# An attention's beginning reordered: normalised input in thirds, projections by need, half of the projections moved into the first four query chunks

### What is the reference?

```python
def _gn(v, G=32, eps=1e-05):
    g = v.reshape(B_, G, C_ // G, H_, W_)
    m = jnp.mean(g, axis=(2, 3, 4), keepdims=True)
    s = jnp.var(g, axis=(2, 3, 4), keepdims=True)
    return ((g - m) / jnp.sqrt(s + eps)).reshape(v.shape)

def _L1_conv_ref(x, Wq, bq, Wk, bk, Wv, bv):
    b, c, h, w = x.shape
    n = h * w
    q = _conv1x1(x, Wq, bq).reshape(b, c, n)
    k = _conv1x1(x, Wk, bk).reshape(b, c, n)
    v = _conv1x1(x, Wv, bv).reshape(b, c, n)
    scores = jnp.einsum('bci,bcj->bij', q, k)
    attn = jax.nn.softmax(scores, axis=-1)
    out = jnp.einsum('bcj,bij->bci', v, attn)
    return out.reshape(b, c, h, w)

x = x + _L0_conv_ref(_gn(x), ...)
x = x + _L1_conv_ref(_gn(x), ...)
```

### What was edited?

The normalised input is computed, copied and subtracted in three pieces of 768 columns in place of one (normalisation) and two halves (the split). Projections get an order of their own (`PROJ`): keys of chunks 0 and 1, queries of chunk 0, then the other keys, then the other queries. Four projections and six blocks of values come first; the other eight projections of batch 0 and the other values are placed behind single units of chunk 0's maxima (`AFTER_UNIT`). Chunk 0's units go stretch of keys by stretch of keys (`unit_place`), so that the first need only the first keys. The low rows of batch 0's first eight projections stay on VectorE, those of the other four go to TensorE and ScalarE, as batch 1's already did. Batch 1's twelve projections move from the stage before chunk 0 into the loops of chunks 0 to 3, three in each, all in PSUM bank 3; the maxima have two banks until unit 80, where before they had two until unit 20. ScalarE's passes for them stand between its exponentials.

```diff
@@ -74,6 +74,15 @@
 PARTS_AT = 4
 COPY_AT, TOQ_AT, BACK_AT = 9, 3, 4
+PROJ = [(0, 0, 0), (0, 0, 1), (0, 1, 0), (0, 0, 2), (0, 0, 3), (0, 0, 4), (0, 0, 5)] \
+    + [(0, 1, c) for c in range(1, NCH)] + [(1, w, c) for w in range(2) for c in range(NCH)]
+LOW_ON_DVE, IN_LEAD = 8, 12
+AFTER_UNIT = {0: "p4", 1: "v6 v7 v8 v9 v10 v11", 2: "p5", 3: "p6 v12 v13 v14 v15", 5: "p7", 6: "v16 v17", 7: "p8",
+              8: "s8 p9", 9: "s9", 10: "p10", 11: "s10", 12: "p11", 13: "s11"}
+UNIT_NEEDS = [2, 3, 4, 6, 6]
+CHUNK_NEEDS = [2, 7, 8, 9, 10, 11, 18, 19, 20, 21, 22, 23]
+THIRD_BANK_FROM = UNITS * 5 + UNITS_AHEAD
+PIECE = N // 3
 MAXU = [(0, 512), (512, 512), (1024, 512), (1536, 512), (2048, 256)]
...
+            def projected(m):
+                if m < LOW_ON_DVE:
+                    pe.wait_ge(S["proj_done"], m + 1)
+                else:
+                    pe.wait_ge(S["rest_done"], m - LOW_ON_DVE + 1)
             def project(m):
-                b, which, c = m // (2 * NCH), m // NCH % 2, m % NCH
-                if m >= 4:
-                    pe.wait_ge(S["proj_done"], m - 3)
-                if m in (0, NCH // 2):
-                    pe.wait_ge(S["g1_low"], 1 + (m > 0))
+                b, which, c = PROJ[m]
+                if m > IN_LEAD:
+                    projected(m - 1)
+                elif m >= 4:
+                    projected(m - 4)
+                pe.wait_ge(S["g1_low"], c // 2 + 1)
                 for part in range(2):
-                    last = mm(ps[0:SR, 3 + m % 4, 0:CH], split("wq" if which else "wk", b, part),
+                    last = mm(ps[0:SR, proj_bank(m), 0:CH], split("wq" if which else "wk", b, part),
                               gst1[:, CH * c:CH * c + CH], start=(part == 0), stop=(part == 1))
                 last.then_inc(S["proj_mm"], 1)
...
+                pe.wait_ge(S["g1_low"], j // 6 + 1)
...
             pe.wait_ge(S["negi"], 1)
-            for m in range(2 * NCH):
+            for m in range(4):
                 project(m)
-            for j in range(16):
+            for j in range(6):
                 values(j)
...
-            pe.wait_ge(S["proj_done"], 2 * NCH)
-            pe.wait_ge(S["zeroed"], 3)
...
             def max_scores(n, i):
                 b, c = divmod(n, NCH)
-                t, u = divmod(i, 5)
+                t, u = unit_place(n, i)
                 k = 15 * n + i
-                if k == UNITS + UNITS_AHEAD:
-                    pe.wait_ge(S["proj_done"], 2 * NCH * B)
+                if n == 0 and i % IT == 0:
+                    projected(UNIT_NEEDS[u])
+                if n and i == 0:
+                    projected(CHUNK_NEEDS[n])
+                if k == THIRD_BANK_FROM:
+                    projected(2 * NCH * B - 1)
                 if last_unit_in_bank(k) >= 0:
                     pe.wait_ge(S["a_max"], last_unit_in_bank(k) + 1)
...
                 if k == 0:
-                    pe.wait_ge(S["proj_done"], 2 * NCH * B)
+                    pe.wait_ge(S["zeroed"], 3)
+                    projected(IN_LEAD - 1)
...
-            for n in range(-1, NCH * B + 1):
+            todo = {"p": project, "s": subtract_high, "v": values}
+            for k in range(UNITS + UNITS_AHEAD):
+                max_scores(*divmod(k, UNITS))
+                for what in AFTER_UNIT.get(k, "").split():
+                    todo[what[0]](int(what[1:]))
+            for n in range(NCH * B + 1):
                 for s in range(STEPS):
                     units = [divmod(u, UNITS) for u in unit_range(n, s)]
-                    first = units[:-3] if n < 0 or len(units) > 3 else []
+                    first = units[:-3] if len(units) > 3 else []
                     for unit in first:
                         max_scores(*unit)
-                    if n < 0:
-                        for m in second_projections(s):
-                            project(m)
-                    if 0 <= n < NCH * B:
+                    if s % 2 and n < 4:
+                        subtract_high(IN_LEAD + 3 * n + s // 2)
+                    if n < NCH * B:
                         for f in range(GROUP):
                             scores(n, GROUP * s + f)
+                    if s % 2 == 0 and n < 4:
+                        project(IN_LEAD + 3 * n + s // 2)
                     for unit in units[len(first):]:
                         max_scores(*unit)
-                    if n < 0:
-                        for m in second_projections(s - 1) if s else []:
-                            subtract_high(m)
                     k = STEPS * n + s - O_LAG
                     if k % 2 and 0 < k < NK:
                         weighted_sums(k - 1)
-                    if n < 0 and s == 0:
-                        values(16)
-                        values(17)
-                    if n < 0 and s == STEPS - 1:
-                        for m in second_projections(s):
-                            subtract_high(m)
                     if s == TOQ_AT and n >= 1:
                         sums_to_queries(n - 1)
                     if s == BACK_AT and n >= 1:
...
-            act.wait_ge(S["g1_ready"], 1)
-            for f in range(2):
-                r = slice(N // 2 * f, N // 2 * f + N // 2)
+            for f in range(3):
+                act.wait_ge(S["g1_ready"], f + 1)
+                r = slice(PIECE * f, PIECE * f + PIECE)
                 nc.scalar.copy(gst1[0:B * C, r], g1[:, r]).then_inc(S["g1_high"], 1)
...
-            for m in range(2 * NCH):
+                act.wait_ge(S["proj_rest"], m + 1 - LOW_ON_DVE)
+                A((qst if which else kst)[b][r, CH * c:CH * c + CH], ps[r, proj_bank(m), 0:CH], ACT.Identity,
+                  bias=wt("bq" if which else "bk", r.start, r.stop)).then_inc(S["rest_done"], 1)
+            for m in range(5):
                 project(m)
             values(0)
+            project(5)
+            project(6)
             values(1)
-            for p in range(STEPS):
-                for m in second_projections(p):
-                    project(m)
-                for m in second_projections(p - 1) if p else []:
-                    low_part(m)
-                if p == 0:
-                    values(2)
-            for m in second_projections(STEPS - 1):
+            project(7)
+            values(2)
+            for m in range(LOW_ON_DVE, IN_LEAD):
+                project(m)
                 low_part(m)
...
                     A(ex[:, k % EX], ps[:, 4 + k % 3, 0:CH], ACT.Exp).then_inc(S["s_exp"], 1)
+                    if n < 4 and j % (2 * GROUP) == GROUP - 1:
+                        project(IN_LEAD + 3 * n + j // (2 * GROUP))
+                    if n < 4 and j % (2 * GROUP) == GROUP:
+                        low_part(IN_LEAD + 3 * n + j // (2 * GROUP))
                     if j == COPY_AT and n:
...
-            V.tensor_scalar(g1[:], x1[:], mv[:, 0:1], rstd, ALU.subtract, ALU.mult).then_inc(S["g1_ready"], 1)
-            dve.wait_ge(S["g1_ready"], 1)
...
+            def g_piece(f):
+                r = slice(PIECE * f, PIECE * f + PIECE)
+                V.tensor_scalar(g1[:, r], x1[:, r], mv[:, 0:1], rstd, ALU.subtract, ALU.mult).then_inc(S["g1_ready"], 1)
+            def g_piece_low(f):
+                r = slice(PIECE * f, PIECE * f + PIECE)
+                dve.wait_ge(S["g1_ready"], f + 1)
                 dve.wait_ge(S["g1_high"], f + 1)
                 V.tensor_tensor(gst1[B * C:P, r], g1[:, r], gst1[0:B * C, r].bitcast(F32), ALU.subtract)\
                     .then_inc(S["g1_low"], 1)
+            for f in range(3):
+                g_piece(f)
+            for f in range(3):
+                g_piece_low(f)
...
-            for m in range(2 * NCH):
-                low_part(m)
             def chunk_max(n, i):
-                t, u = divmod(i, 5)
+                t, u = unit_place(n, i)
                 k = 15 * n + i
                 dve.wait_ge(S["a_mm"], k + 1)
                 V.reduce_max(mx[:, n % 2, t, u:u + 1], ps[:, unit_bank(k), 0:MAXU[u][1]], AX.X).then_inc(S["a_max"], 1)
...
-            for n in range(-1, NCH * B + 1):
+            for m in range(3):
+                low_part(m)
+            for k in range(UNITS + UNITS_AHEAD):
+                chunk_max(*divmod(k, UNITS))
+                for m in {2: [3], 5: [4], 8: [5, 6], 11: [7]}.get(k, []):
+                    low_part(m)
+                if k == UNITS - 1:
+                    max_parts(0)
+            for n in range(NCH * B + 1):
                 for p in range(STEPS):
...
 def unit_range(n, p):
     first = UNITS * (n + 1) + sum(UNITS_AT[:p]) + UNITS_AHEAD
-    if n < 0 and p == 0:
-        first = 0
-    return range(first, min(UNITS * (n + 1) + sum(UNITS_AT[:p + 1]) + UNITS_AHEAD, UNITS * NCH * B))
+    return range(first, min(first + UNITS_AT[p], UNITS * NCH * B))
+def unit_place(n, i):
+    return (i % IT, i // IT) if n == 0 else divmod(i, 5)
+def proj_bank(m):
+    return 3 + m % 4 if m < IN_LEAD else 3
 def unit_bank(k):
```

(52 more changed lines are left out.)

### Where does the old version spend its time?

One profiled execution on the slowest core, in us unless ns is written; L12 is line 12 of the kernel. 1 busy time (PEld: TensorE's weight loads), 2 busy tenths in 40 slices (PEclk: granted clock), 3 DMA queues, 4 the chain that ended last, 5 costly groups with the idle time before them and its releaser, 6 DMA issues.

```text
span 415.7 us, 7082 instructions
## 1 busy us (share of the span) xinstructions
PE 373.9 (90%) x2408; PEld 283.4 (68%) x2408; DVE 300.4 (72%) x547; ACT 258.6 (62%) x594; POOL 250.0 (60%) x245
## 2 busy tenths in 40 slices
PE   4799997798999999777898879999999999999985
PEld 4787986798987899764565666666666566656542
DVE  5659349988898888888575348778777877777622
ACT  2565566888878789864363666566556555655661
POOL 4162466757675557644300029898889889988951
PEclk9999998999999999999895568999999999999999
DMA  5003410361010101000000000000000000000000
GB/s 141 0 2 39 77 50 1 83 82 50 2 51 2 50 2 51 3 0 0 2 0 0 0 2 1 3 5 7 5 3 5 7 8 0 7 6 7 4 4 9
DMA packets 6899, 7.97 MB, mean 19 GB/s; under 512 B 4240, under 2 KB 4880, under 8 KB 6704
## 3 DMA queue, kind: packets, MB, share of 16 engines
q1 hardware_dynamic: 6720, 7.39, 8.8%
q10 hardware_dynamic: 144, 0.14, 0.1%
HBM read 1.47 MB, written 0.59 MB: 5 GB/s over the span
## 4 chain that ended last, share of the span: by engine, by line
PE 60%; DVE 16%; ACT 8%; POOL 7%; issue 5%; DMA 2%; SPq 0%; DVEq 0%; ACTq 0%; POOLq 0%
PE ps L694 12%; PE ps L742 11%; PE ps L725 10%; PE ps L630 4%; PE ps L592 4%; POOL rsum L437 3%; PE ps L617 3%; POOL prob L412 3%; ACT yt L900 3%; PE ps L654 3%; PE ps L604 2%; DVE yb L1128 2%; DVE small L1219 2%; DVE small L1151 2%; PE ps L703 2%
## 5 line engine op out<-in xcount | busy, mean ns | idle before, releaser
L1219 DVE TENSOR_REDUCE small<-ps 128x1 f32<-128x512 f32 (+1 forms) x180 | 106.1, 632 | 45.7 <-PE ps L694 43.4
L977 ACT ACTIVATE ex<-ps 128x384 f32<-128x384 f32 x216 | 91.5, 493 | 68.1 <-PE ps L725 68.0
L456 POOL TENSOR_TENSOR es<-ex 128x384 f32<-128x384 f32 x69 | 69.4, 1006 | 57.2 <-ACT ex L977 41.3
L694 PE MATMUL ps<-kst,qst 96*128 96x512 f32 (+1 forms) x180 | 71.3, 461 | 2.1 <-DVE small L1219 2.1
L459 POOL TENSOR_TENSOR es<-es,ex 128x384 f32<-128x384 f32 x69 | 69.4, 1006 | 5.4
L437 POOL TENSOR_TENSOR rsum<-rsum,prob 128x576 f32<-128x576 f32 x36 | 50.3, 1397 | 35.6 <-DVE rsum L1173 35.6
L694 PEld LDWEIGHTS ps<-kst,qst 96*128 96x128 f32 x180 | 44.8, 263 | 26.1 <-DVE small L1219 25.0
L725 PE MATMUL ps<-qst,kst 98*128 98x384 f32 x216 | 56.8, 367 | 4.3 <-DMA qst<-small 2.4
L742 PE MATMUL ps<-ex,vst 128*32 128x384 f32 x432 | 53.7, 492 | 0.8 <-issue 0.8
L744 PE MATMUL ps<-es,wts 128*32 128x384 f32 x144 | 53.2, 492 | 0.0
L617 PEld LDWEIGHTS ps<-yb,gt 120*128 120x128 f32 x360 | 43.8, 191 | 8.5 <-issue 7.9
(11 more groups left out here) (145 smaller groups left out, 569.2 us busy)
## 6 DMA issues: line engine op xcount, KB each, us to landing
prob<-prob SPq DMA_DIRECT2D x12, 252.0 KB, 2.8
mrest<-mst SPq DMA_DIRECT2D x6, 144.0 KB, 5.7
mst<-mst SPq DMA_DIRECT2D x4, 192.0 KB, 4.6
x<-in_x SPq DMA_DIRECT2D x2, 288.0 KB, 4.2
out<-res SPq DMA_DIRECT2D x12, 48.0 KB, 1.5
wts<-in_w SPq DMA_DIRECT2D x1, 512.0 KB, 5.4
wh<-wl SPq DMA_DIRECT2D x4, 108.0 KB, 3.3
qst<-small SPq DMA_DIRECT2D x24, 1.5 KB, 2.0
```

Source lines behind the costliest of these rows:

```text
L456: own(nc.gpsimd.tensor_tensor(v, ex[:, k % EX], ex[:, (k + 1) % EX], ALU.add))
L694: mm(ps[:, unit_bank(k), 0:MAXU[u][1]], qst[b][0:96, CH * c + t:CH * (c + 1) + t - 2:IT], kst[b][0:96, MAXU[u][0]:MAXU[u][0] + MAXU[u][1]] ...
L977: A(ex[:, k % EX], ps[:, 4 + k % 3, 0:CH], ACT.Exp).then_inc(S["s_exp"], 1)
L1219: V.reduce_max(mx[:, n % 2, t, u:u + 1], ps[:, unit_bank(k), 0:MAXU[u][1]], AX.X).then_inc(S["a_max"], 1)
```

### How fast was the old version?

| what | us |
|---|---|
| time, median of 3 runs (414.35 to 417.55) | 416.92 |
| profiled execution, its own time | 417.47 |
| its span in the trace | 415.7 |
| busy: TensorE matmul | 373.9 (90%) |
| busy: VectorE | 300.4 (72%) |
| busy: ScalarE | 258.6 (62%) |
| busy: GpSimd | 250.0 (60%) |
| normalisation of the second layer starts (VectorE, line 1195) | 203.30 |
| first projection matmul (line 654) | 208.41 |
| first maximum unit (line 694) | 218.24 |
| first score matmul of chunk 0 (line 725) | 245.18 |

### What happened to the run time?

The edit cost 2.3% of the run time.

The changed kernel takes 426.04 us (median; 424.94 to 427.6) against 417.22 us before (414.35 to 417.55): a ratio of 1.023, 95% interval 1.0173 to 1.0286. The profiled execution of the changed kernel took 426.39 us, with a span of 424.5 us, 8.8 us more than before.

A forecast was written before the change was run, and what follows sets the result against it. The prediction took TensorE to be the bound from chunk 0's first score matmul on. Its terms, 416.9 - 12 (beginning) + 6 (moved projections) + 6 (lost bank), gave about 416 us; it predicted 416.0 us, range 408.0 to 424.0.

The forecast's parts named there:

- The beginning: From the first layer's last update to chunk 0's scores: maxima at about 230, scores at about 233, some 12 us earlier.
- the hand-overs: Chunk 0's maxima: passing between VectorE and TensorE, taken at half clock between VectorE's operations, with no size of its own.
- VectorE's own work: Chunk 0's maxima: fifteen reductions of about 0.65 us and five low parts of 0.54 us on VectorE.
- what the first unit waits for: Chunk 0's first maximum: waits for three projections, not twelve and sixteen values; low part of the input 1.16 us a piece.
- That the moved work lands on the bound engine: Chunks 0 to 3: batch 1's twelve projections cost 0.5 us each on full TensorE, 6 us in all.
- ScalarE has room: Chunks 0 to 3: ScalarE can take its two extra passes for the moved projections; no time added.
- The lost bank: Maxima on two banks up to unit 80: about 0.55 us in each of twelve odd steps, 6 to 7 us.
- The sum: Whole kernel: 416.9 - 12 + 6 + 6 = about 416 us, no change.
- The way in which the prediction said the time could end slower: Chunks 0 and 1: stalls and ScalarE's later exponentials keep the clock low, about 426 us; chance of slower 0.28.

### Why was the prediction wrong?

The prediction set a gain of 12 us in the attention's beginning against 6 us for projections moved into full chunks and 6 us for a lost PSUM bank: no change, 416 us, with 424 as the upper end. (A chunk is one of the twelve groups of 384 queries, worked off one after the other. Its maxima are found in 15 units, each a TensorE matmul into a PSUM bank, a section of the memory that takes TensorE's results, and a VectorE reduction that reads it. The projections make queries and keys of the normalised input, which for this is split into a high and a low part.) The kernel became slower, 426.04 us (ratio 1.023, interval 1.0173 to 1.0286).

**The main cause of the slower time is that the change moved work, and with it a PSUM bank, from a stage where TensorE waits into one where it is full, and that this costs 14.6 us while the beginning gains only 5.8.** From the first score matmul to the last copy of summed values the kernel takes 179.66 us in place of 165.08. A chunk with the moved work takes 17.40 us in place of 13.7. Without the moved projections a chunk takes 15.35 us, and with the maxima's third bank put back as well 13.7; that last kernel, which leaves out batch 1's projections, took 410.78 us.

**The beginning: this is the step that failed most.** The prediction had the first unit wait for three projections only, then counted VectorE's work and put the hand-overs to TensorE at half clock, without a number of their own: scores at 233, 12 us earlier. They came at 239.40, 5.8 us earlier. VectorE's own work was right: fifteen reductions and five low parts took 12.4 us, as counted. Two things were missing.

First, what the first unit waits for. The low rows of its three projections are VectorE's, and there they stand behind all three pieces of the input's low part. The prediction had 1.16 us a piece; two took 0.95 us and the third, which the first unit does not need, 2.87 us (2.86 to 2.87 in all five executions of the new order). It ran beside a GpSimd operation that took 3.74 us where it had taken 2.19 before; whether the one slows the other was not tried. So TensorE has no work between 209.1 and 211.5 us, and about 1.9 us of that is the third piece's excess over the others (an estimate from these times).

Second, the hand-overs. Between the first unit and the last reduction of chunk 0's maxima VectorE stood idle for 12.0 us, mostly behind TensorE, which has values and projections to compute between the units. TensorE does them at the lower clock, which it fell to at about 211 us, in that wait. Six blocks of values take it 2.41 us so, and 1.26 us at the higher clock. With eleven idle matmuls in the wait ahead of the first unit and seven in two later ones the clock held until nearly 224 us, the scores started at 234.98, 4.4 us of the missing 6.4 us, and the time was 421.54 us. The third piece took 2.86 us in that run too, and the clock was low again from 224 us on; the other 2 us were not split between them. The Trainium skill says in "Perfetto Trace Analysis", section "Matmul Optimizations", that the engine scales power with utilisation, so matmuls should run back to back. The run with idle matmuls agrees: from 215 to 219 us its granted clock is 1.00 where the changed kernel has 0.50. The kernel before does not: its clock fell at about 217.8 us with TensorE busy for all of the 2 us from 216 to 218.

**That the moved work lands on the bound engine: right in kind, too small in size.** The prediction priced a projection at 0.5 us, by two matmuls and a subtraction at full clock, 6 us for twelve. In chunks at full clock the price is 0.68 us, 8.2 us for twelve. About 0.5 us is the three matmuls. The rest shows in the timeline at the next three score matmuls: from the first of them to the work behind them it is 0.70 us, where it is 0.53 with two banks and no projection. ScalarE's extra pass stands between the exponentials that these matmuls wait for; that it is the cause is read from the order and was not tried by itself. The prediction had said that ScalarE has room, and by its busy share (62%) it has. Taking the twelve out of the changed kernel gave back 9.8 us; the other 1.6 us lie in chunk 0 and are put down to the clock. A run in which chunk 0 held no projection at all took 15.9 us for it where another took 12.8, and the clock came back at about 253 us in the one and about 244 in the other. What sets that moment was not settled.

**The lost bank: right, and its price about as forecast.** The prediction had 0.55 us in each of twelve odd steps (a chunk has six steps, three of them odd), 6 to 7 us. With two banks put alone into the kernel before, a chunk grew by 1.67 us, 0.56 us for each odd step. In the profiled execution that makes 4.7 us from the first score matmul on, as chunk 0 took no longer for it (12.5 us against 12.8); but in it chunk 0 ran at the lower clock for 3.4 us, in the kernel before for 6.7. By the medians of the whole kernels the two banks cost 8.4 us there, and 6.2 us in the changed kernel without its moved projections (a single run against a median of ten); the part on the sum estimates 5.8. The rule that fits is in the Trainium skill, "Perfetto Trace Analysis", section "Optimizing Tensor Performance": independent matmul groups should rotate through different PSUM banks, so that the evacuation of one overlaps the next group's matmuls. This case's trace agrees: with two banks in place of three, the last unit of three waits for a reduction of about 0.65 us.

**The sum.** Forecast: -12 + 6 + 6 = 0, which is 416.9 us and was put down as 416. Measured in the profiled executions: -5.8 + 9.8 + 4.7 = 8.7, beside a difference of spans of 8.8 us. The clock of chunk 0 is in the last two of these terms. If a us at the lower clock there costs a third of a us (3.2 us in 9.8, from the two runs with the same chunk 0), they become about 8.2 for the projections, 5.8 for the bank and 0.7 for the clock; that is an estimate. The way in which the prediction said the time could end slower, a clock that stays low through chunks 0 and 1, gave the right number, 426 us, by luck: chunks 1 to 3, at 17.40 us, run at full clock.

### What carries over to other kernels?

Work moved out of a stage with waits into a stage where the same engine is full is paid there to the last matmul, with the hand-overs that it needs besides; the stage that it leaves must get shorter by more than that, and here it did not. A PSUM bank taken from a pipeline is a cost of its own: count how many matmuls run before the one that needs the bank again, and how long its reader takes. When a beginning is reordered, look at what stands ahead of the first result on every engine, not only at what the result needs, and look for the first long wait in the new order: here it went with the fall of TensorE's clock. Where the clock returns at another moment in each execution, a difference of two profiled executions holds that too: compare stages at the same clock, and the times of several runs.

### What was not expected of the hardware?

A wait of 2.39 us of TensorE went with a fall of the granted clock to 0.50 that lasted to about 248.5 us, although TensorE was busy for 11.97 of 15 us from 220 to 235. Eighteen idle matmuls in that wait and two later ones moved the fall to nearly 224 us. In the kernel before, the clock fell at about 217.8 us though from the first projection (208.41) on no two matmuls started more than 0.45 us apart, so it does not fall behind a long wait alone. There it was back at 1.00 from 242 to 244 us, where TensorE was busy for 1.15 of 2 us, and at 0.50 again from 246 to 250, where it was busy throughout. The moment of its return in chunk 0 lay between about 244 and 253 us in executions with the same work.

One VectorE operation took three times as long as two others of the same shape, 2.87 us against 0.95, in every execution of the new order.
